# SyncE's step with the load of tile k+6 issued ahead of the store of tile k-10

## The edit

In each of SyncE's steps the load of tile k+6 is issued ahead of the store of tile k-10. The waits and the transfers are the same; only their order in SyncE's program differs.

```diff
                     if k % TILES == 3 and g.exists():
                         load_flags(g)
+                    if tile(i, k + X_LEAD).exists() and not (isinstance(i, int) and tile(i, k + X_LEAD).first() < X_FIRST):
+                        load(tile(i, k + X_LEAD))
                     if tile(i, k - OUT_LAG).exists():
                         store(tile(i, k - OUT_LAG))
-                    if tile(i, k + X_LEAD).exists() and not (isinstance(i, int) and tile(i, k + X_LEAD).first() < X_FIRST):
-                        load(tile(i, k + X_LEAD))
```

## What the kernel has to compute

```python
h = jnp.maximum(_layernorm(x, axis=-1), 0.0)
# per head: ft = h W^T; a1, a2 = sums of ft * attn_l, ft * attn_r
e = jax.nn.leaky_relu(a1[src] + a2[dst], negative_slope=0.2)
w = jnp.exp(e - segment_max(e, dst)[dst])
alpha = w / jnp.maximum(segment_sum(w, dst)[dst], 1e-16)
agg = segment_sum(alpha[:, :, None] * ft[src], dst)
x = x + relu(agg + einsum('nhd,od->nho', h, W_res))
```

## Baseline

| what | value |
|---|---|
| median of three runs | 1964.29 us (1962.11 to 1967.09) |
| profiled execution, time / span | 1958.02 us / 1956.1 us |
| TensorE (PE) busy | 1870.5 us, 96% |
| VectorE (DVE) busy | 1582.5 us, 81% |
| GpSimd (POOL) busy | 1299.7 us, 66% |
| ScalarE (ACT) busy | 1086.2 us, 56% |
| load of a tile, issue to landing, min/median/max | 3.1 / 4.5 / 8.2 us |
| store of a tile, issue to landing, median | 3.8 us |
| share of the chain of waits, PE / DVE / DMA | 72% / 11% / 9% |
| granted TensorE clock, mean | 0.996 |

### Profiler output for the unedited kernel

The page is one execution under the profiler, slowest core; times in us unless marked ns, Lnnn a source line. Parts: engine busy times, 40 slices in busy tenths (PEclk is TensorE's granted clock), DMA queues, the critical chain, the costliest instruction groups (busy, mean ns, idle before and its releaser), DMA issues.

```text
span 1956.1 us, 104253 instructions
## 1 busy us (share of the span) xinstructions
PE 1870.5 (96%) x42794; PEld 1353.7 (69%) x42794; DVE 1582.5 (81%) x4288; ACT 1086.2 (56%) x2378; POOL 1299.7 (66%) x1269
## 2 busy tenths in 40 slices
PE   2899999999999999999999999999999999999996
PEld 1677777677767767776676777677677767777774
DVE  7888888788878878887887888788788878888873
ACT  1756555555655555565565566556556656555650
POOL 4776677577667667666666666666666666677661
PEclk9999999999999999999999999999999999999999
DMA  4466666566666666666666667666666766666652
GB/s 155 155 230 229 223 220 233 196 220 233 226 200 223 227 211 215 230 230 204 218 219 208 230 226 231 214 226 230 203 229 226 230 203 223 229 221 228 224 192 105
DMA packets 153598, 419.44 MB, mean 214 GB/s; under 512 B 23311, under 2 KB 32412, under 8 KB 153090
## 3 DMA queue, kind: packets, MB, share of 16 engines
q1 hardware_dynamic: 131826, 334.19, 48.7%
q0 software_dynamic: 21264, 78.31, 15.1%
HBM read 282.21 MB, written 156.12 MB: 224 GB/s over the span
## 4 chain that ended last, share of the span: by engine, by line
PE 72%; DVE 11%; DMA 9%; issue 5%; SPq 1%; ACT 1%; POOL 1%; DVEq 0%; POOLq 0%; ACTq 0%
PE op L1013 22%; PE tp L941 19%; PE op L1017 14%; PE gp L978 9%; DMA x_in<-in_x 8%; PE soft_bank L961 6%; DVE x_in L743 3%; DVE stats L633 2%; DVE stats L710 2%; PE soft_bank L987 1%; PE soft_bank L968 1%; DVE onehotT L750 1%; PE soft_bank L997 1%; SPq L364 1%; DVE own L718 1%
## 5 line engine op out<-in xcount | busy, mean ns | idle before, releaser
L1013 PE MATMUL op<-g_in,onehot 128*64 128x384 f32 (+1 forms) x2112 | 591.9, 496 | 21.4 <-DVE x_in L743 21.1
L484 POOL TENSOR_TENSOR g_in<-g_in,alpha 128x768 f32<-128x768 f32 x264 | 386.8, 1466 | 174.7 <-DVE alpha L787 174.7
L477 POOL TENSOR_SCALAR hn<-x_in,rstd,shift 128x768 f32<-128x768 f32 x396 | 385.0, 973 | 143.5 <-DVE shift L736 126.3
L743 DVE SCALAR_TENSOR_TENSOR x_in<-op,x_in 128x384 f32<-128x384 f32 x792 | 402.2, 549 | 84.6 <-PE op L1017 81.6
L1017 PEld LDWEIGHTS op<-wres_bd,hT 64*64 64x64 f32 x19008 | 314.3, 134 | 224.5 <-issue 224.5
L633 DVE BATCH_NORM_STATS2 stats<-x_in 128x6 f32<-128x384 f32 x792 | 401.8, 549 | 82.0 <-DMA x_in<-in_x 80.4
L555 ACT ACTIVATE hT<-tp 128x384 f32<-128x384 f32 x792 | 351.0, 502 | 209.8 <-PE tp L941 205.4
L562 ACT COPY heT<-tp 128x384 f32<-128x384 f32 x528 | 227.3, 482 | 272.8 <-PE tp L941 272.6
L468 POOL TENSOR_TENSOR rstd<-veps,neg_half 128x4 f32<-128x4 f32 x198 | 207.4, 1047 | 248.2 <-DVE veps L731 244.9
L1017 PE MATMUL op<-wres_bd,hT 64*64 64x64 f32 x19008 | 368.6, 222 | 0.0
L1013 PEld LDWEIGHTS op<-g_in,onehot 128*64 128x64 f32 (+1 forms) x2112 | 246.6, 164 | 168.3 <-issue 65.9
(11 more groups left out here) (115 smaller groups left out, 1063.8 us busy)
## 6 DMA issues: line engine op xcount, KB each, us to landing
x_in<-in_x SPq DMA_DIRECT2D x396, 384.0 KB, 4.5
out<-x_in SPq DMA_DIRECT2D x396, 384.0 KB, 3.8
locq<-loc_dram SPq DMA_DIRECT2D x66, 192.0 KB
segq<-seg_dram SPq DMA_DIRECT2D x66, 129.0 KB
g_in<-in_x,idx POOLq DMA_INDIRECT x264, 4.1
v<-v_dram SPq DMA_DIRECT2D x1, 384.0 KB
seg_dram<-seg SPq DMA_DIRECT2D x2, 129.0 KB
loc_dram<-win_near SPq DMA_DIRECT2D x2, 64.0 KB
```

What stands on the lines that cost most here:

```text
L477: nc.gpsimd.tensor_scalar(hn[:, t.ring(2), :], x_in[:, t.ring(X_RING), :], rstd[:, at, 0:1], shift[:, at, 0:1], ALU.mult, ALU.add).then_in ...
L484: nc.gpsimd.tensor_tensor(of_slot, of_slot, by_head, ALU.mult).then_inc(scaled, 1)
L743: v.scalar_tensor_tensor(rows_of[:, a], op[:, a, 0:HALF].rearrange("p (q d) -> p q d", d=D), 0.0, rows_of[:, a], ALU.max, ALU.add).then_in ...
L1013: mm(op[into:into + many, a, 0:HALF], onehot[:, r, at:at + many], of_side, start=True, stop=False)
```

## Timing with the edit

The edit saved 0.68% of the run time.

With the change the kernel takes 1951.12 us in the median (1948.04 to 1953.53, 4 runs), and the kernel before takes 1964.01 us (1962.11 to 1967.09, 4 runs). The ratio is 0.9932, with a 95% interval of 0.9912 to 0.9952: 12.9 us, or 0.7%, faster.

The account below looks back on a forecast made before the run. TensorE, 96% busy, was taken to bound the kernel nearly throughout. From half or more of 12.2 us of its waits, and 15 us from the loop's passes, partly something else, it took 9 us, predicting 1955 us, range 1944 to 1966.

Parts of the forecast that it names:

- the half of 12.2 and 15: TensorE's waits for VectorE's finish, 12.2 us, half or more regained; loop passes' excess, 15 us, partly something else; 9 us taken.
- A load leaves one step earlier: SyncE's load goes without its own step's store, right behind the previous step's store, some 4.7 us earlier.
- VectorE's 80 us of waits all but vanish: VectorE's waits for loads, 79.9 us in 132 places, should all but vanish.
- Little of it is on TensorE's path: TensorE waited only 12.2 us for VectorE's finish of a tile, ahead of the one-hot matmuls, between 100 and 1900 us.
- half or more of 12.2 us: TensorE's waits for VectorE's finish: half or more comes back, since a VectorE that doesn't wait catches up sooner.
- The passes of the loop as a check of the size: Four passes took 173.7 us, three 171.2; losing 1.4 us over eleven passes' worth of work would be 15 us.
- part of the excess is something else: Caution on the loop passes' 15 us: not all of it is due to loads, so 9 us was taken.
- No new contention: Transfers keep number and size, and each load still follows a store closely, so no new contention is expected.
- the load's own wait rarely holds: SyncE's load waits for the store twelve tiles behind, issued a step earlier and landing in 3.8 us; rarely held.
- each load still follows a store closely: In SyncE's queue loads stay close behind stores, the ground given for expecting no new contention.
- The way to the other side: SyncE's load waiting for an old store delays next stores; 0.1 us in 396 steps gives about 2000 us; slower: 0.05.

## Afterwards

### Why the prediction was right

The prediction was 1955 us, 9 us faster, in a range of 1944 to 1966; measured were 1951.12 us, 12.9 faster. The direction and the mechanism hold, the size was too small, and the readings that supported it were weak. The 9 us were chosen between the half of 12.2 and 15, and that 12.9 lies so near is in part luck.

The main cause: VectorE no longer waits for the loads of the tiles, and so TensorE waits less for VectorE. In the kernel before, a tile's load left right behind the store of its step, which has to wait for VectorE's finish of a tile, and VectorE was free for those rows less than one step later: in one stretch 4.30 us after the issue, where the rows took 5.02 us to land. With only that wait taken away (statistics taken from the rows of the tile before, no transfer moved) the kernel took 1949.78 us, and with the change 1947.82, both against 1966.59 on the same chip.

**A load leaves one step earlier.** Right. With the old order and the load of tile k+7 in place of k+6 the kernel took 1949.35 us against the same 1966.59, the same gain: the order inside SyncE's step is only a way to a longer lead. The opposite control, the load first in the step but of tile k+5, with the small transfers behind it, took 1961.95 us against 1962.26.

The prediction gave a load 4.7 us to land before, and 8.2 us as the most that it takes. Both are somewhat off. The step is 4.8 us (1208.67 us for seven passes of 36 steps), but the load leaves 0.56 us behind the store, which leaves some 4.2 us, near the 4.30 above. And between 100 and 1900 us no landing in this trace took more than 6.1 us. This is why one step more, 8.63 us in a stretch of the kernel after, removes the waits entirely.

**VectorE's 80 us of waits all but vanish.** Right: 79.9 us in 132 places in one trace of the kernel before and 120.0 in another, none after.

**Little of it is on TensorE's path.** Right in kind: TensorE was 96% busy before and after, and 80 to 120 us of waits gone from VectorE brought 12.9.

**The size: half or more of 12.2 us.** This is the term that was too small, for two reasons.

First, the 12.2 us of TensorE's waits for VectorE's finish of a tile came from a single execution, 1958.02 us, while the timed ones of the same kernel had a median of 1964.29. A second trace of the kernel before, in an execution of 1972.59 us, has 18.1 us of this wait; the changed kernel has 3.9 and 5.5 us in two traces. That the profiled execution was 6 us faster than the median could be seen before the result was known.

Second, this row is not the whole of what the wait costs TensorE, nor is all of it gained. Compared at equal mean clock, the span fell by 9.8 us (0.996) and by 19.1 us (0.994). Of that, TensorE's idle time gave 4.1 and 11.5 us, less than the 6.7 and 14.2 us by which the row fell, and its busy time gave 5.7 and 7.6 us, on which the prediction put nothing. With only VectorE's wait removed the busy time fell too, from 1878.4 to 1871.0 us at a clock of 0.994.

What that part of the busy time consists of stays open. The waits of TensorE's weight loads for the same finish are twice as large as those of its matmuls (before 22.9 us against 12.2, in the second trace 37.2 against 18.1, after 5.8 against 3.9), so the matmuls' row alone may not be all that TensorE waited. The Trainium skill, page "Perfetto Trace Analysis", section "Tensor Engine Instruction (MATMUL, LD_WEIGHTS)", says that the profiler estimates the end of such an instruction and does not observe it. No run here shows whether stalls are counted as busy time for that reason.

**The passes of the loop as a check of the size.** Weak, though it gave the right order. The prediction took four passes of 173.7 us and three of 171.2, and counted eleven times the 1.4 us between the mean of all seven (172.7) and the fast three. It said that the slower ones have more loads in the chain. That holds for three of them; the first, from 367.65 to 541.02 us, has no long wait for a load in the chain at all. Windows of the kernel before on those passes (window, length and TensorE's busy time, instructions, granted clock, DMA share, GB/s):

```profile
367.65:541.02 173.37, 169.71 (x3891) 0.99 0.67 219
541.02:714.63 173.61, 169.11 (x3891) 1.00 0.67 220
714.63:887.63 173.00, 170.18 (x3891) 0.99 0.67 220
887.63:1062.63 175.00, 169.88 (x3891) 0.99 0.67 216
1062.63:1234.03 171.40, 168.49 (x3891) 1.00 0.68 223
1234.03:1404.85 170.82, 168.48 (x3891) 1.00 0.68 223
1404.85:1576.32 171.47, 168.62 (x3891) 1.00 0.68 222
```

The busy time of the slow four is 169.72 us on average, that of the fast three 168.53. So 1.2 of the 2.5 us between them is TensorE being busy longer. Three of the four had a mean clock of 0.99; 0.01 of 173 us is 1.7 us (an estimate), which over four passes is 1.3 us each and accounts for it. The prediction's caution, that part of the excess is something else, was needed: it is about half. Over seven passes the mean was 172.7 and 174.3 us in the two traces of the kernel before, and 172.2 and 171.7 in those of the changed one.

**No new contention, and the load's own wait rarely holds.** Right: loads landed in 4.5 us in the median before (4.7 in a second trace) and 4.5 after, stores in 3.3 instead of 3.8, and SyncE waited at the load for 0.8 us in two places. With the old order and a lead of seven this wait grew to 11.7 us in 25 places, and the time was still 1949.35. But that each load still follows a store closely holds in four of six steps only: in the other two a small transfer (the places or the flags of a group) now stands between them, and one load left 1.72 us behind its store. The prediction did not see this.

**The way to the other side.** The prediction named the load's wait for an old store as what could make the kernel slower. That did not happen. The runs show a dearer way in the same lines: a small transfer between the store and a load that is short of time. With the changed order and a lead of five such a transfer stood there in two of six steps, one load shown left 1.45 us behind the store instead of 0.56, and the kernel took 2000.44 us against 1966.59; with the small transfer put behind the load again it took 1961.95 against 1962.26, on another chip. The change puts the transfer in the same place and escapes this since it also gives the load a whole step.

### What to carry to other kernels

A load queued behind a store that waits for compute begins when that compute ends; count its lead from there, in steps, and compare it with the landing time, not with the position in the program. Where the two are about equal (a step of 4.8 us less 0.56 behind the store, against a median landing of 4.5), one more tile of lead is cheap if the ring has the room, and here it did not matter whether it came from the order or from the constant. At that edge the price is steep: 0.9 us more in a third of the steps took the kernel from 0.9991 to 1.0171 of the time before (1961.95 and 2000.44 us), while a whole step more gained 13 to 19 us. And before taking a wait from a trace as the size of a gain, compare the profiled execution with the median of the timed ones, and compare traces of two kernels at equal mean clock.

### What the runs showed of the hardware

Each pass of the loop (36 tiles, some 172 us) has a pause of TensorE at its beginning, behind a VectorE that waits for nothing that the profile shows. In seven passes of each of the eight traces here TensorE's pause was 0.9 to 2.8 us and VectorE's 2.8 to 4.8. The change leaves it. The timeline after, at the jump near 1053 us:

```profile
1057.53 0.16 DVE L736 SCALAR_TENSOR_TENSOR shift<-own,rstd 128x4 f32<-128x4 f32 x1 [3.81 <-issue]
...
1059.15 1.04 PE L987 MATMUL soft_bank<-onehotT,a 96*32 96x128 f32 x16 [1.88 <-ACT a L572]
...
1060.55 1.54 PE L941 MATMUL tp<-ident,hn 128*128 128x128 f32 x6
```

and the windows of the same trace around it (window, length and TensorE's busy time, instructions, granted clock, DMA share, GB/s):

```profile
1056.00:1059.15 3.15, 1.27 (x28) 1.00 0.36 129
1059.15:1064.00 4.85, 4.85 (x54) 0.65 0.56 167
1064.00:1070.00 6.00, 6.00 (x164) 1.00 0.60 189
```

After the pause of 1.88 us the granted clock was 0.65 on average for 4.85 us, which is a stretch at the lower level of 1.2 GHz within one at 2.4, and six transposes took 1.54 us; elsewhere in this trace they take 0.8 to 0.9. In the kernel before, at the jump near 1062 us, the pause was 1.55 us and six transposes behind it took 0.88:

```profile
1067.93 0.64 PE L987 MATMUL soft_bank<-onehotT,a 96*32 96x128 f32 x16 [1.55 <-ACT a L572]
...
1068.73 0.88 PE L941 MATMUL tp<-ident,hn 128*128 128x128 f32 x6
```

Over the 56 passes, 25 of the 30 with a pause of 1.7 us or more had a mean clock below 1.00, and 6 of the 26 with a shorter one. So the two go together, but the length of the pause alone does not decide. Two passes of the changed kernel's second trace show the exceptions, the first with a pause of 1.87 us, the second with one of 0.90:

```profile
709.55:880.54 170.99, 168.03 (x3891) 1.00 0.71 222
1223.46:1395.26 171.80, 169.98 (x3891) 0.99 0.71 222
```

The busy time at 0.99 is 1.95 us longer for the same work. That the pause is what lowers the clock was only read from these traces, and no kernel without the pause was run. The changed kernel's first trace had six of its seven passes at 0.99, the one before three of seven, which is a part of why this pair of profiles shows so little of the gain.
